# Wide cross-attention on eight cores: value products in 64x64 array tiles over two PSUM banks, and transposes placed ahead of the scores

## The chip, the cores and the metric

The kernel runs on one Trainium2 chip, on 8 cores. Each core has a matrix engine (PE, with its weight loads listed apart as PEld), a vector engine (DVE), a scalar engine (ACT), GpSimd (POOL) and a sync engine (SP) that issues the DMAs. Each engine runs its own instructions in order and meets the others at semaphores. The cores exchange nothing: each computes 8 of the 64 sequences. The metric is device time in microseconds (us) of the slowest core.

## What is computed

Four layers act on `x` (64 sequences of 64 tokens, 256 features) with a context of the same shape: two narrow attentions (16 heads of 16), an MLP, a channel attention, and then the part that matters here, two *wide* cross-attentions (16 heads of 128, one learned extra key and value per head), and an MLP. In the reference a wide layer is:

```python
kh = concat([kh, bias_k], axis=1);  vh = concat([vh, bias_v], axis=1)      # 64 keys + 1
logits = einsum('bqhk,bthk->bhqt', qh, kh) / sqrt(128)
ctx = einsum('bhqt,bthk->bqhk', softmax(logits), vh)
x = res + ctx.reshape(b, q, 16 * 128) @ wo + bo
```

Everything is in float32; large products are split into high and low parts, so that each costs three passes.

## The kernel before

A core holds 512 tokens in 4 tiles of 128, two sequences to a tile. The two wide layers (`i` = 0, 1; here the first and the second) each loop over the heads in **iterations** `it`, and the heads are staged one behind the other. What one head `h` goes through, engine by engine:

- PE `wide_query` (L819): 6 matmuls of 512 columns, into one PSUM bank; ACT `wide_read_query` (L1182) copies it to `q_wide` and frees the bank for the next query.
- PE `wide_score` (L833, matmuls at L844): 8 matmuls with 64 weight columns, which lie in two column halves of the array. The trace shows each float32 matmul as two records, so a score is 16 records.
- softmax: DVE `wide_shift` (L1556: maximum, subtraction), ACT `wide_exponent` (L1189), DVE `wide_invert_sums` (L1568), POOL `wide_normalise` (L1753), which writes `probs_wide`.
- PE `wide_turn` (L849, matmuls at L856): two 128x128 transposes of `probs_wide` into the lower half of `turn_bank`.
- ACT `wide_read_turned` (L1194): two copies of 64 rows each into the diagonal blocks of `probsT_wide`, whose other blocks POOL set to zero once (L1816).
- PE `wide_attend` (L860, matmuls at L866): 4 matmuls, one for each tile, 128 weight columns, 128 moving columns. Both sequences of a tile are contracted at once, and the zero blocks keep them apart.
- ACT `wide_head_high` (L1206) and DVE `wide_head_rest` (L1575) read the bank, add the learned value and make the high and low parts; the DVE part ends with `w_head_low`. "The remainder of head h" below is that moment.
- PE `wide_project` (L870, matmuls at L884): 12 matmuls with the output weights. In the second layer the later heads do only half of it in the loop, or none.

Between these, PE does **pieces** (`fill`): key and value projections of coming heads, from the table `FILL`: two pieces in each of the iterations 4 to 15 of the first layer; in the second layer one in iterations 0 and 2, two in 4, 5, 6 and 8, and none from 9 on. A piece is 1.4 us of PE work. Its result is read by ACT (key) or DVE (value) before the next piece may use the bank.

The order on PE in iteration `it` (L896) is: query of head it+1, score of head it, first piece, turn of head it-1, attend of head it-2, second piece, projection of head it-3. On ACT (L1214): read of the query, key piece, exponent of it, read of the turned it-1, high part of it-2. On DVE (L1590): shift of it, value piece, sums of it, remainder of it-2.

## Time and profile before

| | |
|---|---|
| Time, median of 3 runs | 431.91 us (431.47 to 432.11) |
| The profiled execution's own time | 431.01 us |
| Its span on the slowest core (core 1) | 429.0 us; cores 424.9 to 429.0 |
| PE busy | 404.4 us (94%), weight loads 351.8 us (82%) |
| DVE, ACT, POOL busy | 252.3 (59%), 245.2 (57%), 130.0 us (30%) |
| First wide layer | scores from 186.0 us on; second from 310.3 us on, last attend at 391.5 us |

The span runs from the first to the last instruction of the core; the device time has some 2 us around it. Line numbers (L866) are those of the kernel before. In a timeline row the first two numbers are the start and the length in us; rows of one engine that overlap are pipelined, so the cost of a group on PE is read from its start to the start of the next group, not from its length. An idle time in brackets names what ended it.

### The profile page before, as it was taken

The numbers are of one execution on the slowest core, as the hardware profiler recorded it, in microseconds if no ns is written. First come the engines' busy times: TensorE is split into PE (matmuls) and PEld (weight loads), VectorE is DVE, ScalarE is ACT, GpSimd is POOL, SyncE is SP. The second block draws the span as 40 slices with busy tenths as digits, with TensorE's granted clock in tenths as the row PEclk, the third lists the DMA queues.
The fourth block names the chain that finished last, engine by engine and source line by source line (L and its number), as shares of the span: only waits on it lengthen the run. The fifth ranks groups of instructions, "written<-read, shape, count | busy, mean of one in ns | idle before, by whom it ended". The sixth has DMA issues, their size and how long they took to land.

```text
span 429.0 us, 8257 instructions; the slowest of 8 cores (424.9 to 429.0 us)
## 1 busy us (share of the span) xinstructions
PE 404.4 (94%) x3170; PEld 351.8 (82%) x3170; DVE 252.3 (59%) x501; ACT 245.2 (57%) x458; POOL 130.0 (30%) x136
## 2 busy tenths in 40 slices
PE   6888999998999999899999999999899999999897
PEld 5776888787898766678988878898778888878897
DVE  6668678584757546656444553547364536566743
ACT  2767734835676455537554555355556454667662
POOL 3445232732140302326251451343035410111300
PEclk9689999999999999999999999999999999999999
DMA  6947050230124200503032053125110103011001
GB/s 173 281 125 197 2 147 1 42 108 2 50 63 141 93 2 0 196 2 112 15 122 75 2 174 121 56 97 156 64 51 0 50 2 95 34 70 51 0 2 50
DMA packets 9990, 32.41 MB, mean 76 GB/s; under 512 B 1312, under 2 KB 3168, under 8 KB 9952
## 3 DMA queue, kind: packets, MB, share of 16 engines
q1 hardware_dynamic: 9952, 31.88, 23.7%
q8 instruction: 26, 0.43, 0.4%
q14 instruction: 12, 0.10, 0.1%
HBM read 30.31 MB, written 0.52 MB: 72 GB/s over the span
## 4 chain that ended last, share of the span: by engine, by line
PE 61%; issue 17%; DVE 9%; POOL 5%; DMA 4%; ACT 2%; SPq 1%; POOLq 0%; DVEq 0%; ACTq 0%
PE bank L479 29%; PE bank L724 5%; PE bank L884 5%; PE bank L866 4%; PE bank L625 3%; PE bank L595 3%; DMA early_store<-in_ctxT 3%; PE bank L844 2%; POOL probs_wide L1758 2%; DVE x_norm L1329 2%; PE bank L779 2%; DMA chain_raw<-in_chain 1%; PE bank L463 1%; PE bank L856 1%; PE bank L605 1%
## 5 line engine op out<-in xcount | busy, mean ns | idle before, releaser
L1758 POOL TENSOR_TENSOR probs_wide<-exp_wide,inv_sum 128x256 f32<-128x256 f32 x32 | 21.5, 672 | 122.6 <-DVE inv_sum L1573 122.6
L1286 DVE TENSOR_TENSOR chain_lo<-chain_raw,chain_hi 128x1024 fp32r<-128x1024 f32 x28 | 44.2, 1588 | 12.3 <-ACT chain_hi L982 12.3
L1186 ACT ACTIVATE q_wide<-bank,columns 128x512 f32<-128x512 f32 x32 | 22.0, 686 | 37.6 <-PE bank L479 37.4
L479 PE MATMUL bank<-xT_hi,chain_hi 128*128 128x256 f32 (+1 forms) x148 | 39.0, 346 | 3.2 <-DVE chain_lo L1286 2.3
L479 PE MATMUL bank<-xT_lo,chain_hi 128*128 128x256 f32 (+1 forms) x148 | 37.2, 334 | 0.3 <-DVE xT_lo L1343 0.2
L479 PE MATMUL bank<-xT_hi,chain_lo 128*128 128x256 f32 (+1 forms) x148 | 36.8, 330 | 0.0
L982 ACT ACTIVATE chain_hi<-chain_raw 128x1024 fp32r<-128x1024 f32 x28 | 29.2, 1051 | 12.2 <-DMA chain_raw<-in_chain 8.5
L1561 DVE TENSOR_REDUCE row_max<-bank 128x4 f32<-128x260 f32 x32 | 13.6, 424 | 37.9 <-PE bank L844 37.9
L1715 POOL TENSOR_TENSOR kv_lo<-kv_raw,kv_hi 128x1024 fp32r<-128x1024 f32 x11 | 26.3, 2391 | 22.4 <-ACT kv_hi L988 22.2
L1694 POOL TENSOR_TENSOR rstd<-rstd,minus_half 128x2 f32<-128x2 f32 x14 | 10.2, 729 | 72.2 <-DVE rstd L1322 72.2
L479 PE MATMUL bank<-kv_hi,cT_hi 128*128 128x256 f32 x128 | 28.4, 304 | 3.0 <-DVE late_store L1300 0.9
L1579 DVE SCALAR_TENSOR_TENSOR head_lo<-bank,columns,head_hi 128x512 fp32r<-128x512 f32 x26 | 19.5, 751 | 19.1 <-ACT head_hi L1211 19.1
L884 PE MATMUL bank<-chain_hi,head_hi 128*128 128x256 f32 x104 | 30.0, 288 | 0.0
L884 PE MATMUL bank<-chain_lo,head_hi 128*128 128x256 f32 x104 | 29.1, 280 | 0.0
L884 PE MATMUL bank<-chain_hi,head_lo 128*128 128x256 f32 x104 | 29.1, 280 | 0.0
L1736 POOL TENSOR_TENSOR probs<-probs,row_max 128x512 f32<-128x512 f32 x16 | 17.7, 1106 | 35.5 <-DVE row_max L1395 35.5
L479 PEld LDWEIGHTS bank<-xT_lo,chain_hi 128*128 128x128 f32 x148 | 25.3, 193 | 3.6 <-DVE xT_lo L1343 0.9
L1202 ACT ACTIVATE probsT_wide<-bank 64x256 f32<-64x256 f32 x64 | 23.9, 374 | 7.5 <-PE bank L856 6.7
L479 PEld LDWEIGHTS bank<-xT_hi,chain_lo 128*128 128x128 f32 x148 | 25.4, 193 | 2.7
L479 PEld LDWEIGHTS bank<-xT_hi,chain_hi 128*128 128x128 f32 x148 | 23.4, 194 | 5.0 <-DVE chain_lo L1286 2.5
L1192 ACT ACTIVATE exp_wide<-exp_wide 128x260 f32<-128x260 f32 x32 | 13.4, 418 | 23.2 <-DVE exp_wide L1564 23.1
L479 PE MATMUL bank<-kv_lo,cT_hi 128*128 128x256 f32 x128 | 25.7, 282 | 0.0
(199 smaller groups left out, 1120.7 us busy)
## 6 DMA issues: line engine op xcount, KB each, us to landing
chain_raw<-in_chain SPq DMA_DIRECT2D x28, 512.0 KB, 3.9
kv_raw<-in_kv SPq DMA_DIRECT2D x11, 768.0 KB, 4.5
contexts<-in_kv SPq DMA_DIRECT2D x5, 768.0 KB, 5.0
v_there<-v_here SPq DMA_DIRECT2D x8, 128.0 KB, 3.6
rows<-in_rows SPq DMA_DIRECT2D x1, 640.0 KB, 10.1
contexts<-in_ctx SPq DMA_DIRECT2D x2, 256.0 KB, 3.4
x_norm<-in_xT SPq DMA_DIRECT2D x1, 512.0 KB, 8.1
early_store<-in_ctxT SPq DMA_DIRECT2D x1, 512.0 KB, 13.8
```

Source lines behind the costliest of these rows:

```text
L479: mm = pe.matmul(to, stationary(left, k), moving(right, k), start=(n == 0 and k == 0), stop=(n == len(parts) - 1 and k == depth - 1))
L724: mm = pe.matmul(bank[:, first:first + D], left[:, at % HIDDEN_DEPTH, i * HALF + t * P:i * HALF + (t + 1) * P], right[:, (2 * j + i) % 4, ...
L866: mm = pe.matmul(wide_head_bank(i, h)[:, t * P:(t + 1) * P], value_store(u)[:, t, h % 2 * WHD:(h % 2 + 1) * WHD], probsT_wide[:, h % 2, t, ...
L884: mm = pe.matmul(wide_out_banks[s][:, u * D:(u + 1) * D], left[:, t * P:(t + 1) * P], right[:, h % 4, :], start=(h == 0 and u == 0 and k = ...
L982: nc.scalar.activation(chain_hi[:, b % CHAIN_SLOTS, :], chain_raw[:, b % CHAIN_RAW, :], ACT.Identity).then_inc(chain_high, 1)
L1186: nc.scalar.activation(q_wide[:, h % 2, :], front[0][:, :], ACT.Identity, bias=col(f"bq_w{i}", h)).then_inc(front_read[0], 1)
L1202: nc.scalar.activation(probsT_wide[s, h % 2, :, s], turn_bank[s, 0:HALF].rearrange("p (t n) -> p t n", n=SEQ), ACT.Identity).then_inc(w_tu ...
L1286: nc.vector.tensor_tensor(chain_lo[:, at, :], chain_raw[:, b % CHAIN_RAW, :], chain_hi[:, at, :].bitcast(F32), ALU.subtract).then_inc(chai ...
L1579: nc.vector.scalar_tensor_tensor(out=low, in0=wide_head_bank(i, h)[:, :], scalar=col(f"bias_v_w{i}", h), in1=high.bitcast(F32), op0=ALU.ad ...
L1715: nc.gpsimd.tensor_tensor(kv_lo[:, at, :], raw_of(u)[:, 0:BLOCK], kv_hi[:, at, :].bitcast(F32), ALU.subtract).then_inc(kv_low, 1)
L1736: nc.gpsimd.tensor_tensor(probs[:, at, :, :], probs[:, at, :, :], top, ALU.subtract).then_inc(shifted, 1)
L1758: nc.gpsimd.tensor_tensor(probs_wide[:, h % 2, :, :], exp_wide[:, h % 2, :, 0:SEQ], inv, ALU.mult).then_inc(w_normed, 1)
```

## The change

`wide_attend` no longer contracts both sequences of a tile at once. Each of the 4 matmuls becomes four with 64 weight rows, 64 weight columns and 64 moving columns, one for each quarter of the array: rows `part` (the sequence) by columns `to` (half of the head's 128 features). The two sequences write to two banks: the lower half of the bank used before and the upper half of `turn_bank` (for the last head of the second layer two other banks). `probsT_wide` loses its zero blocks: one copy of 128x256 replaces two of 64x256, and the memset with its semaphore goes. The high part and the remainder of a head now take two instructions each, one per bank.

Since a bank that holds turned probabilities now also receives attended values, two waits are new on PE: `wide_turn` of head h also waits for the remainder of head h-2, and `wide_attend` of head h waits until head h+1 has been turned *and read*. The order changes with it: on PE the turn goes ahead of the first piece and of the score, and the attend follows the score directly; on ACT the read of the turned goes ahead of the key piece and the exponent; on DVE the value piece goes ahead of the shift. The last score of a layer now follows an attend. Late heads of the second layer, which alternated between two banks, no longer do, but for the last.

```diff
-            return kv_bank if i == 1 and h > LATE_HEADS and h % 2 else banks[7]
+            if i == 1 and h == HEADS - 1:
+                return kv_bank[:, 0:HALF], score_banks[0][:, 0:HALF]
+            return banks[7][:, 0:HALF], turn_bank[:, HALF:TOK]
...
             def wide_turn(i, h):
                 n = HEADS * i + h
                 pe.wait_ge(w_normed, n + 1)
-                wait_count(pe, w_turned_read, 2 * n)
+                wait_count(pe, w_turned_read, n)
+                wait_count(pe, w_head_low, n - 1)
...
-                pe.wait_ge(w_turned_read, 2 * (n + 1))
+                pe.wait_ge(w_turned_read, n + 1 if h == HEADS - 1 else n + 2)
                 pe.wait_ge(value_read, 2 * (u + 1))
-                wait_count(pe, w_head_low, n - 1 if i == 1 and h > LATE_HEADS else n)
+                wait_count(pe, w_head_low, n - 1 if i == 1 and h == HEADS - 1 else n)
                 for t in range(TILES):
-                    mm = pe.matmul(wide_head_bank(i, h)[:, t * P:(t + 1) * P], value_store(u)[:, t, h % 2 * WHD:(h % 2 + 1) * WHD],
-                                   probsT_wide[:, h % 2, t, :], start=True, stop=True)
+                    for to in HALVES:
+                        for bank, part in zip(wide_head_banks(i, h), HALVES):
+                            first = h % 2 * WHD + to.start
+                            mm = pe.matmul(bank[to, t * SEQ:(t + 1) * SEQ], value_store(u)[part, t, first:first + SEQ],
+                                           probsT_wide[part, h % 2, t * SEQ:(t + 1) * SEQ], start=True, stop=True)
...
-                    if it < HEADS - 1:
-                        wide_score(i, it)
-                    fill(f"wide{i}", it, pieces=slice(0, 1))
                     if 1 <= it < HEADS + 1:
                         late_projections(i, it, "turn")
                         wide_turn(i, it - 1)
+                    fill(f"wide{i}", it, pieces=slice(0, 1))
+                    if it < HEADS - 1:
+                        wide_score(i, it)
+                    if 2 <= it < HEADS + 1 or it == HEADS + 1 and i == 0:
+                        wide_attend(i, it - 2)
                     if it == HEADS - 2:
                         wide_score(i, HEADS - 1)
-                    if 2 <= it < HEADS + 1 or it == HEADS + 1 and i == 0:
-                        wide_attend(i, it - 2)
...
-                for s in HALVES:
-                    nc.scalar.activation(probsT_wide[s, h % 2, :, s],
-                                         turn_bank[s, 0:HALF].rearrange("p (t n) -> p t n", n=SEQ),
-                                         ACT.Identity).then_inc(w_turned_read, 1)
+                nc.scalar.activation(probsT_wide[:, h % 2, :], turn_bank[:, 0:HALF], ACT.Identity).then_inc(w_turned_read, 1)
...
-                nc.scalar.activation(wide_head(i, h)[0], wide_head_bank(i, h)[:, :], ACT.Identity,
-                                     bias=col(f"bias_v_w{i}", h)).then_inc(w_head_high, 1)
+                for j, bank in enumerate(wide_head_banks(i, h)):
+                    last = nc.scalar.activation(of_sequence(wide_head(i, h)[0], j), bank.rearrange("p (t n) -> p t n", n=SEQ),
+                                                ACT.Identity, bias=col(f"bias_v_w{i}", h))
+                last.then_inc(w_head_high, 1)
```

On PE, at the start of the first layer (iterations 1 and 2), this stood before; the rows of L479 are queries, L844 is a score, L856 a turn, L866 an attend:

```order
L479 MATMUL bank<-xT_hi,chain_hi 128x512 x2
L479 MATMUL bank<-xT_hi,chain_lo 128x512 x2
L479 MATMUL bank<-xT_lo,chain_hi 128x512 x2
L844 MATMUL bank<-early_store,q_wide 64x65 x8
L856 MATMUL bank<-ident,probs_wide 128x128 x2
L479 MATMUL bank<-xT_hi,chain_hi 128x512 x2
L479 MATMUL bank<-xT_hi,chain_lo 128x512 x2
L479 MATMUL bank<-xT_lo,chain_hi 128x512 x2
L844 MATMUL bank<-early_store,q_wide 64x65 x8
L856 MATMUL bank<-ident,probs_wide 128x128 x2
L866 MATMUL bank<-probsT_wide,early_store 128x128 x4
```

And this stands there on PE now (query, score, turn and attend are at L485, L850, L863 and L876):

```order
L485 MATMUL bank<-xT_hi,chain_hi 128x512 x2
L485 MATMUL bank<-xT_hi,chain_lo 128x512 x2
L485 MATMUL bank<-xT_lo,chain_hi 128x512 x2
L863 MATMUL bank<-ident,probs_wide 128x128 x2
L850 MATMUL bank<-early_store,q_wide 64x65 x8
L485 MATMUL bank<-xT_hi,chain_hi 128x512 x2
L485 MATMUL bank<-xT_hi,chain_lo 128x512 x2
L485 MATMUL bank<-xT_lo,chain_hi 128x512 x2
L863 MATMUL bank<-ident,probs_wide 128x128 x2
L850 MATMUL bank<-early_store,q_wide 64x65 x8
L876 MATMUL bank<-probsT_wide,early_store 64x64 x16
```

The turn of a head stood behind the next head's score; now it stands ahead of it.

On PE, an iteration of the first layer with a key piece on each side now reads (before, the score stood ahead of the first piece, and the turn behind it, next to the attend):

```order
L485 MATMUL bank<-xT_lo,chain_hi 128x512 x2
L863 MATMUL bank<-ident,probs_wide 128x128 x2
L485 MATMUL bank<-cT_hi,kv_hi 128x512 x2
L485 MATMUL bank<-cT_hi,kv_lo 128x512 x2
L485 MATMUL bank<-cT_lo,kv_hi 128x512 x2
L850 MATMUL bank<-late_store,q_wide 64x65 x8
L876 MATMUL bank<-probsT_wide,late_store 64x64 x16
L485 MATMUL bank<-cT_hi,kv_hi 128x512 x2
L485 MATMUL bank<-cT_hi,kv_lo 128x512 x2
L485 MATMUL bank<-cT_lo,kv_hi 128x512 x2
```

The score and the attend have come together, and the piece stands between a turn and the attend that waits for its read.

## Rows read from the trace of the kernel before

**Rows 1.** Page, part 1: busy us of each engine, share, instructions.

```profile
PE 404.4 (94%) x3170; PEld 351.8 (82%) x3170; DVE 252.3 (59%) x501; ACT 245.2 (57%) x458; POOL 130.0 (30%) x136
```

**Rows 2.** Timeline, second layer, an iteration without pieces, all engines: start, length.

```profile
362.65 0.73 PE L844 MATMUL bank<-early_store,q_wide 128*64 128x65 f32 x16
362.76 0.69 ACT L1186 ACTIVATE q_wide<-bank,columns 128x512 f32<-128x512 f32 x1 [2.59 <-PE bank L479]
...
364.35 0.42 ACT L1192 ACTIVATE exp_wide<-exp_wide 128x260 f32<-128x260 f32 x1 [0.90 <-DVE exp_wide L1564]
...
365.51 0.61 POOL L1758 TENSOR_TENSOR probs_wide<-exp_wide,inv_sum 128x256 f32<-128x256 f32 x1 [6.17 <-DVE inv_sum L1573]
...
367.35 0.74 PE L844 MATMUL bank<-early_store,q_wide 128*64 128x65 f32 x16
```

**Rows 3.** Chain that ended last, first layer, an iteration with pieces: start, length.

```profile
261.72 0.67 PE bank L844 x16
262.38 1.59 PE bank L479 x6
263.97 0.22 PE bank L856 x2
264.19 0.89 PE bank L866 x8
...
266.46 1.41 PE bank L884 x12
267.87 1.39 PE bank L479 x6
```

**Rows 4.** Timeline, narrow attention: records with 64 weight columns in one column half.

```profile
39.09 1.12 PE L625 MATMUL bank<-v_block,probsT 128*64 128x34 f32 x16
...
40.14 0.48 PE L595 MATMUL bank<-k_block,q_block 128*128 128x256 f32 x1
```

**Rows 5.** Groups by line and shape: count, busy us, mean ns of one.

```profile
L1414 DVE SCALAR_TENSOR_TENSOR headT_lo<-bank,columns,headT_hi 128x256 fp32r<-128x256 f32 x4 | 1.8, 480 | 2.9 <-ACT headT_hi L1084 2.9
L1084 ACT ACTIVATE headT_hi<-bank,columns 128x256 fp32r<-128x256 f32 x4 | 1.7, 470 | 1.4 <-PE bank L463 1.4
L1084 ACT ACTIVATE headT_hi<-bank 128x256 fp32r<-128x256 f32 x4 | 1.3, 382 | 0.5 <-PE bank L463 0.5
```

**Rows 6.** Timeline, start of the first layer.

```profile
186.03 0.73 PE L844 MATMUL bank<-early_store,q_wide 128*64 128x65 f32 x16
...
189.56 0.44 PE L856 MATMUL bank<-ident,probs_wide 128*128 128x128 f32 x2 [0.32 <-POOL probs_wide L1758]
...
196.65 0.36 PE L884 MATMUL bank<-chain_hi,head_hi 128*128 128x256 f32 x1
```

**Rows 7.** Timeline, start of the second layer.

```profile
310.33 0.73 PE L844 MATMUL bank<-early_store,q_wide 128*64 128x65 f32 x16
...
314.03 1.50 POOL L1758 TENSOR_TENSOR probs_wide<-exp_wide,inv_sum 128x256 f32<-128x256 f32 x1 [12.22 <-DVE inv_sum L1573]
...
323.90 0.36 PE L884 MATMUL bank<-chain_hi,head_hi 128*128 128x256 f32 x1
```

**Rows 8.** Timeline, first layer: a piece that waits for DVE.

```profile
257.23 0.50 PE L479 MATMUL bank<-kv_hi,cT_hi 128*128 128x256 f32 x2 [0.92 <-DVE late_store L1300]
```

**Rows 9.** Timeline, end of the second layer.

```profile
376.10 0.73 PE L844 MATMUL bank<-early_store,q_wide 128*64 128x65 f32 x16
...
380.12 0.74 PE L844 MATMUL bank<-early_store,q_wide 128*64 128x65 f32 x16
...
387.77 0.44 PE L856 MATMUL bank<-ident,probs_wide 128*128 128x128 f32 x2 [0.50 <-POOL probs_wide L1758]
...
391.50 1.16 PE L866 MATMUL bank<-probsT_wide,late_store 128*128 128x128 f32 x8
```

**Rows 10.** Timeline, end of the first layer.

```profile
289.12 0.38 PE L856 MATMUL bank<-ident,probs_wide 128*128 128x128 f32 x2
...
292.94 0.37 PE L884 MATMUL bank<-chain_hi,head_hi 128*128 128x256 f32 x1
```

More of the change, by code:

```diff
@@ L305, in bank_of_piece, with wide_head_banks, of_sequence @@
             return turn_bank if piece in IN_TURN_BANK else kv_bank
-        def wide_head_bank(i, h):
-            return kv_bank if i == 1 and h > LATE_HEADS and h % 2 else banks[7]
+        def wide_head_banks(i, h):
+            if i == 1 and h == HEADS - 1:
+                return kv_bank[:, 0:HALF], score_banks[0][:, 0:HALF]
+            return banks[7][:, 0:HALF], turn_bank[:, HALF:TOK]
+        def of_sequence(head, j):
+            return head.rearrange("p (t j n) -> p j t n", j=2, n=SEQ)[:, j]
         def wide_head(i, h):
@@ L357, in cross_attention_stack @@
                                        "turned_read"))
-        w_zeroed, w_attended, w_head_high, w_head_low, w_projected, side_full, side_added = (sem(f"wide_{s}") for s in (
-            "zeroed", "attended", "head_high", "head_low", "projected", "side_full", "side_added"))
+        w_attended, w_head_high, w_head_low, w_projected, side_full, side_added = (sem(f"wide_{s}") for s in (
+            "attended", "head_high", "head_low", "projected", "side_full", "side_added"))
         stored, preloaded = sem("stored"), sem("preloaded")
@@ L1578, in wide_head_rest @@
                 high, low = wide_head(i, h)
-                nc.vector.scalar_tensor_tensor(out=low, in0=wide_head_bank(i, h)[:, :], scalar=col(f"bias_v_w{i}", h),
-                                               in1=high.bitcast(F32), op0=ALU.add,
-                                               op1=ALU.subtract).then_inc(w_head_low, 1)
+                for j, bank in enumerate(wide_head_banks(i, h)):
+                    last = nc.vector.scalar_tensor_tensor(out=of_sequence(low, j), in0=bank.rearrange("p (t n) -> p t n", n=SEQ),
+                                                          scalar=col(f"bias_v_w{i}", h), in1=of_sequence(high.bitcast(F32), j),
+                                                          op0=ALU.add, op1=ALU.subtract)
+                last.then_inc(w_head_low, 1)
             def wide_add(i, r):
@@ L1592, in wide @@
                 for it in range(HEADS + 2):
+                    fill(f"wide{i}", it, pieces=slice(0, 1))
                     if it < HEADS - 1:
@@ L1597, in wide @@
                         wide_shift(i, HEADS - 1)
-                    fill(f"wide{i}", it, pieces=slice(0, 1))
                     if it < HEADS:
@@ L1814, in _ @@
             invert_deviation("x3", 0)
-            pool.wait_ge(normalised, 2 * NORMS.index("channel") + 2)
-            nc.gpsimd.memset(probsT_wide[:].rearrange("p a t n -> p (a t n)"), 0.0).then_inc(w_zeroed, 1)
             for slot in range(7, UNITS + 3):
```

10 lines of the change are left out of this document (4 added, 6 removed).

## The prediction

> **What bounds the kernel now.** The page's busy times come first: PE works 94% of the span, ACT, DVE and POOL far less [rows 1]. So ask what PE does in a wide layer, and what it waits for there. The chain that ended last answers for an iteration with pieces: score 0.67, piece 1.59, turn 0.22, attend 0.89, second piece (of 1.39 too), projection 1.41, query 1.39 us, one behind the other with no gap [rows 3]. There only PE time counts. The timeline of an iteration without pieces shows the other limit [rows 2]: from the score's start at 362.65 to the end of POOL's product at 366.12 pass 3.47 us, through DVE, ACT, DVE and POOL. The kernel before hides them, as the turn of a head stands behind the next head's score: score to score is 4.70 us. Where a layer starts there is less to hide them behind, and PE already waits for POOL at 189.56, 3.53 us behind the score [rows 6].
>
> **What the attend costs now and then.** Before: 0.89 us for 8 records [rows 3]. After: 32 records, 8 in each quarter of the array. Nothing in the trace uses a quarter, so I bound it. With 64 weight columns in one column half, 16 records take 1.05 us to the next group, change of mode included [rows 4]; (1.12 less the last record's 0.22) over 15 gaps is 60 ns a record. The score has 16 records and takes 0.67 us [rows 3]; at 60 ns, one behind the other, it would take 0.96, so its two column halves do run side by side. I take the same for the four quarters: 8 records deep, 8 x 0.06 = 0.48 us. Far ends: 16 deep 0.96, 32 deep 1.92.
>
> A group in another array mode also pays for the change. The piece behind the score takes 1.59 instead of 1.39, so a score costs 0.67 + 0.20 = 0.87 us, of which 0.48 are records and 0.39 the change in and the change out, some 0.2 each [rows 3]. Attend now follows score directly, so an iteration has three changes instead of two. The attend costs 0.48 + 0.2 = 0.68 against 0.89: **0.21 us saved a head**, 0.4 if the third change is free, 0 if it costs double.
>
> A rule of the Trainium skill would spoil this: TensorEngine Tiling (Array Packing), Instruction Overhead, says that each matmul has about 60 cycles of overhead on trn2 and that a dimension which is already small should not be tiled. At 2.4 GHz that is an estimate of 25 ns for each of 32 records, 0.8 us instead of 0.48, and an iteration would lose 0.1 instead of gaining 0.21, about 5 us more over the kernel than below. No row of before decides it, as the score's 16 records in 0.67 us are 42 ns apiece.
>
> **Part by part**, as differences to the profiled execution (431.0 us; the median of the runs is 0.9 above it).
>
> *1. Iterations with a piece on both sides*: 12 in the first layer, 4 in the second. The read of the turned probabilities happens under the first piece, the softmax under 5 us of work. 16 x 0.21 = **-3.4 us** (-6.4 to 0).
>
> *2. A value piece waits less.* At 257.23 PE had waited 0.92 us for DVE's read of a value piece, which stood behind the shift [rows 8]. DVE now reads ahead of the shift, whose two operations take some 0.9 us. **-0.7** (-0.9 to 0).
>
> *3. The layers' starts.* Iterations 1 to 3 have no projection in front of the turn and (first layer) no pieces, and the turn now stands ahead of the next score: the softmax of a head can hide only behind attend and query. First layer: turn 0 waits for the same product, 189.56 [rows 6]. Score 1 follows 0.31 later (0.22 and a change), at 189.87 (before: already done). Turn 1 then can't come before 189.87 + 3.5 = 193.4; the query in between ends at 192. Score 2 at 193.7. Turn 2 has two releases: the product at +3.5, and, newly, the remainder of head 0. The exponent ends 2.12 us behind a score's start [rows 2]; then ACT's two parts at 0.47 with bias and DVE's two at 0.48 [rows 5], with hand-over 0.03 each: 2.12 + 0.94 + 0.96 + 0.06 = 4.08. So turn 2 at 197.8, score 3 at 198.1, attend 0.6 behind it, projection 0.68 later: 199.4, against 196.65 [rows 6]: +2.7. Second layer: the first piece (1.45 with its change) now goes ahead of score 0, which moves from 310.33 to 311.8. Turn 0 at 311.8 + 3.5 + 0.9, since POOL's product took 1.50 instead of 0.61 there [rows 7, 2]: 316.2. Score 1 at 316.5, turn 1 at 320.0, piece and score 2 at 321.7, turn 2 at 325.8, projection at 326.1 + 1.28 = 327.4 against 323.90 [rows 7]: +3.5. Together **+6.2** (+3 to +7.5).
>
> *4. Iterations without pieces*, 7, 9 and 10 of the second layer. The attend waits for a read that begins only now: ACT first copies the query (0.69, from 0.11 behind where the next group starts [rows 2]), then the turned (0.38 without bias [rows 5]); attend can start 1.04 behind the score's start instead of 0.6. Then 0.68 + 1.41 + 1.39 + 0.31 to the next score: 4.83 against 4.70. 3 x 0.13 = **+0.4**. In 11 and 12 the projection is halved and the remainder ends last: 4.08 + 0.31 = 4.39 against 4.02 [rows 9]: **+0.7**.
>
> *5. The end of the second layer.* From 13 on there is no projection to fill with. Before, turn 14 came 387.77 - 380.12 = 7.65 behind score 13 [rows 9]. Now score 14 comes 4.39 behind it, and turn 14 some 4.55 behind that (DVE does the shift of head 15 first, 0.9, then sums and a remainder): 8.94, +1.3. Behind turn 14 stand read, attend 13, its two-part remainder, and only then turn 15: 0.38 + 0.4 + 0.07 + 0.68 + 1.9 = 3.5; then read and attend 14 (0.85 + 0.68) and half a projection (0.75): attend 15 5.8 behind turn 14, before 391.50 - 387.77 = 3.73 [rows 9]; the attend itself is 0.2 shorter. +1.9. The alternating banks that are gone were made for this place. Together **+3.2** (+1.5 to +4).
>
> *6. The end of the first layer*: turn 15 to the projection behind the last attend took 3.82 [rows 10]. Now read 0.85, attend 0.68, remainder 0.2 + 0.97 + 0.96, attend 0.68: 4.3. **+0.5**.
>
> *7. Nothing*: POOL's memset goes, on an engine that is 30% busy [rows 1]. ACT and DVE do a little less and a little more for each head, off the path but where named in 3 to 6.
>
> Sum: -3.4 - 0.7 + 6.2 + 0.4 + 0.7 + 3.2 + 0.5 = **+6.9**: 437.9 for the profiled execution, on the median 431.9 + 6.9 = 438.8. Since in 3 and 5 each wait is taken at its full length, I forecast 438.0.
>
> **Rivals.**
>
> *A. The quarters run two at a time.* This is also what a second rule of the skill gives (TensorE: Matmul & The Clock Gate, The mechanism): a weight load overlaps matmuls in flight only where the row group differs, so column halves would take turns. The score's 0.67 us for records that would take 0.96 in turn speaks against that rule here [rows 3, 4]. Price, whatever the reason: 16 deep, 0.48 us more in the 16 iterations of part 1, in three of part 4 and in three attends of the ends, 22 x 0.48 = +10.6: 448. (All one behind the other: 22 x 1.44 = 32 more, 470.)
>
> *B. It gets faster: PE's saved time counts and the waits hide.* The mechanism is the order: with turn and score adjacent, the softmax starts no later than before, and if the work behind a score (0.6 attend, 0.68, query 1.39: 2.7 us) covers it, parts 3 and 5 vanish. Then -3.4 - 0.7 + 1 = -3: 429, and 426 if the third change of mode is free. It decides at a latency of 2.7 us from score to released turn. Against it: 3.47 and 3.53 us in two places [rows 2, 6]. For it: the waits are my construction, and if they cost under 40% of it the sign turns.
>
> *C. No change*: the waits of parts 3 to 6 (11.0 together) cost 40% of that, and the rest comes as I take it: -4.1 + 4.4 = +0.3, within 0.2%.
>
> **How the numbers follow.** The forecast's mechanism (packed quarters, waits at starts and end) has 0.58 and reaches from 434 to 442; A has 0.11, all in turn 0.02; B 0.20; C 0.09. This kernel can be told from no change to about 0.2%, 0.9 us. Slower: 0.58 + 0.13 = 0.71, less 0.01 for the low edge: 0.70; same 0.08; faster 0.22. The range goes to 429 below (half of B is left out) and 446 above (A's 448 is left out, its lower half not): some 2 in 10 outside.
>
> **What would show each step.** Attend to the next group on PE: 0.6 to 0.7 us (packed), 1.1 (A), 2 (in turn). In iterations with pieces, score to score 7.3 instead of 7.54 us. PE idle ahead of turns 1 and 2 of both layers, ended by POOL's product or by DVE's remainder, 1 us or more each; the first layer's first projection some 2.7 us later than now, the second's 3.5 later, each relative to its score 0. From turn 14 to attend 15 some 5.8 us. The prediction would be wrong if ACT or DVE ran the split halves much faster than the rows for 128x256, if a quarter's records were shorter than 60 ns, or if PE turned out to wait in iterations with pieces.

## The result, and the profile after

| | before | after |
|---|---|---|
| Time, median | 431.69 us (430.92 to 432.11) | 442.41 us (441.81 to 443.63) |
| Profiled execution, span of its slowest core | 431.01, 429.0 us (core 1) | 441.81, 439.8 us (core 7) |
| Ratio | | 1.0254, 95% interval 1.0227 to 1.0281 |

The change costs 10.7 us. The forecast was 438.0 with a range of 429 to 446, and a chance of 0.70 for slower. In some executions the cores of one die or both show a lower granted clock and a longer time; the times and ratios below leave those out. The page after, part 1:

```profile
PE 404.0 (92%) x3938; PEld 345.4 (79%) x3938; DVE 258.5 (59%) x533; ACT 236.7 (54%) x458; POOL 128.8 (29%) x135
```

PE is as busy as before, 404 us [rows 1], in a span that is 10.8 us longer: what came is waiting. The attends are shorter, but the mean granted clock of the core on the page is 0.977 against 0.988, and at a lower clock a matmul counts longer (see the end of the second layer). Where the waiting sits is seen by cutting the span at marks that both kernels have: the start of a score (S), turn (T), attend (A) or projection (P) of a head. Each cell is the median over the eight cores of the time from one mark to the next (the cores agree within 0.1 us but for P3 to P12, T14 to A15 and A15 to the end); the last column is what the prediction's parts say for the stretch.

| stretch | before | after | difference | forecast |
|---|---|---|---|---|
| layer 1, S0 to P0 (start) | 10.62 | 13.34 | +2.72 | +2.7 |
| P0 to P3 (iterations 4 to 6) | 22.99 | 24.18 | +1.19 | -0.6 |
| P3 to P12 (7 to 15) | 68.08 | 67.17 | -0.91 | -2.6 |
| P12 to the projection behind A15 | 5.23 | 5.55 | +0.32 | +0.5 |
| on to S0 of layer 2 | 17.39 | 19.07 | +1.68 | +1.5 |
| layer 2, S0 to P0 | 13.57 | 14.77 | +1.20 | +2.0 |
| P0 to P6 (4 to 9) | 40.51 | 39.51 | -1.00 | -0.6 |
| P6 to S13 (10 to 12) | 15.72 | 16.40 | +0.68 | +0.8 |
| S13 to T14 | 7.64 | 8.65 | +1.01 | +1.3 |
| T14 to A15 | 3.72 | 6.94 | +3.22 | +2.1 |
| A15 to the end | 37.55 | 37.80 | +0.25 | -0.2 |
| sum | | | +10.4 | +6.9 |

**The start of the first layer**, timeline of core 7 (L850 score, L863 turn, L876 attend, L894 projection; compare [rows 6]):

```profile
185.01 0.73 PE L850 MATMUL bank<-early_store,q_wide 128*64 128x65 f32 x16
...
188.54 0.44 PE L863 MATMUL bank<-ident,probs_wide 128*128 128x128 f32 x2 [0.98 <-POOL probs_wide L1767]
...
192.44 0.44 PE L863 MATMUL bank<-ident,probs_wide 128*128 128x128 f32 x2 [1.22 <-POOL probs_wide L1767]
...
196.71 0.41 PE L863 MATMUL bank<-ident,probs_wide 128*128 128x128 f32 x2 [0.95 <-DVE head_lo L1587]
...
197.72 0.69 PE L876 MATMUL bank<-probsT_wide,early_store 64*64 64x64 f32 x32
198.34 0.38 PE L894 MATMUL bank<-chain_hi,head_hi 128*128 128x256 f32 x1
...
199.84 1.30 POOL L1713 TENSOR_TENSOR x<-x,rows 128x512 f32<-128x512 f32 x1
...
201.09 1.60 POOL L1767 TENSOR_TENSOR probs_wide<-exp_wide,inv_sum 128x256 f32<-128x256 f32 x1
202.74 0.44 PE L863 MATMUL bank<-ident,probs_wide 128*128 128x128 f32 x2 [1.38 <-POOL probs_wide L1767]
```

Turns 0 and 1 wait for POOL's product and turn 2 for the remainder of head 0; turn 1 comes 7.43 us behind score 0, turn 2 11.70. The attend's 32 records take 0.62 us to the next group (197.72 to 198.34). Turn 3 waits another 1.38 us, which no part of the prediction has: POOL first adds rows to x for 1.30 us, and the product behind that takes 1.60.

**The second layer** starts alike, but turn 0 comes 3.53 us behind score 0: the slow product of [rows 7] took 0.61 us this time.

```profile
316.52 0.74 PE L850 MATMUL bank<-early_store,q_wide 128*64 128x65 f32 x16
319.39 0.61 POOL L1767 TENSOR_TENSOR probs_wide<-exp_wide,inv_sum 128x256 f32<-128x256 f32 x1 [12.82 <-DVE inv_sum L1580]
320.05 0.44 PE L863 MATMUL bank<-ident,probs_wide 128*128 128x128 f32 x2 [1.21 <-POOL probs_wide L1767]
...
331.30 0.38 PE L894 MATMUL bank<-chain_hi,head_hi 128*128 128x256 f32 x1
```

**Iterations with pieces.** An undisturbed one takes 7.28 to 7.33 us (226.98 to 234.31), against 7.5 to 7.6 before. But where a new unit of keys and values begins, the first piece, which no longer has a score (0.67 us [rows 3]) ahead of it, waits for POOL:

```profile
226.98 0.73 PE L850 MATMUL bank<-late_store,q_wide 128*64 128x65 f32 x16
...
234.31 0.73 PE L850 MATMUL bank<-late_store,q_wide 128*64 128x65 f32 x16
...
247.22 0.38 PE L863 MATMUL bank<-ident,probs_wide 128*128 128x128 f32 x2
247.92 0.73 PE L485 MATMUL bank<-cT_hi,kv_hi 128*128 128x512 f32 x2 [0.31 <-POOL kv_lo L1724]
```

From this turn to the piece pass 0.70 instead of 0.14 us, three times in the first layer. In one iteration a late DMA of weights decides: ACT, which works in order, waits 3.13 us for it in front of the read of the turned, and PE 1.69 us for that read:

```profile
257.26 1.06 ACT L992 ACTIVATE chain_hi<-chain_raw 128x1024 fp32r<-128x1024 f32 x1 [3.13 <-DMA chain_raw<-in_chain]
...
259.22 0.69 PE L876 MATMUL bank<-probsT_wide,late_store 64*64 64x64 f32 x32 [1.69 <-ACT probsT_wide L1209]
```

This one is not the same on all cores: P7 to P12 takes 36.9 to 39.6 us after (core 7 is the worst) and 37.8 to 40.5 before, where core 2 is the worst. So both kernels are open to it. The medians of the table leave out its extremes, not the wait itself: from score 11 to score 12, where it lies, the median of the cores is 8.70 us after and 8.83 before, 1.4 and 1.3 more than an undisturbed iteration.

**Iterations without pieces** of the second layer: 4.71 us (before 4.70 to 4.73 [rows 2]). The wait for ACT's read of the turned is 0.17:

```profile
369.27 0.73 PE L850 MATMUL bank<-early_store,q_wide 128*64 128x65 f32 x16
370.18 0.69 PE L876 MATMUL bank<-probsT_wide,late_store 64*64 64x64 f32 x32 [0.17 <-ACT probsT_wide L1209]
...
373.98 0.73 PE L850 MATMUL bank<-early_store,q_wide 128*64 128x65 f32 x16
```

**The end of the second layer**, core 7 (compare [rows 9]):

```profile
387.20 0.73 PE L850 MATMUL bank<-early_store,q_wide 128*64 128x65 f32 x16
...
395.85 0.41 PE L863 MATMUL bank<-ident,probs_wide 128*128 128x128 f32 x2 [1.48 <-DVE kv_lo L1587]
396.73 1.08 PE L876 MATMUL bank<-probsT_wide,early_store 64*64 64x64 f32 x32 [0.47 <-ACT probsT_wide L1209]
399.76 0.65 PE L863 MATMUL bank<-ident,probs_wide 128*128 128x128 f32 x2 [0.37 <-DVE kv_lo L1587]
400.88 0.69 PE L876 MATMUL bank<-probsT_wide,late_store 64*64 64x64 f32 x32 [0.47 <-ACT probsT_wide L1209]
...
402.41 0.69 PE L876 MATMUL bank<-probsT_wide,late_store 64*64 64x64 f32 x32
```

Each turn waits for a remainder, each attend for a read. T14 to A15 is 6.0 us on cores 2 and 5, at a granted clock of 1.00, and 6.1 to 7.4 on the others, at 0.97 down to 0.59. The stretches by engine show it; this is core 0 (first line), and core 2 over the same steps (columns: length, then PE, PEld, DVE, ACT, POOL busy, granted clock, DMA share, GB/s):

```profile
389.60:397.70 8.10, 6.58 (x105) 5.30 (x108) 3.58 (x7) 3.69 (x8) 0.61 (x1) 0.61 0.20 67
```

```profile
394.90:401.60 6.70, 4.60 (x113) 3.64 (x113) 3.24 (x7) 3.70 (x8) 0.61 (x1) 1.00 0.13 35
```

Same waits (1.47 us ahead of turn 14 on both), but core 0 was granted 0.61 of the clock, which is the 1.2 GHz level for most of it, and core 2 all of it. PE's waits from the first score to the last attend, core 7, largest first (us in total, times, longest):

```profile
PE bank L863 <- POOL probs_wide L1767: 6.4, 6, 1.4
PE bank L876 <- ACT probsT_wide L1209: 3.8, 8, 1.7
PE bank L863 <- DVE kv_lo L1587: 3.1, 4, 1.5
PE bank L863 <- DVE head_lo L1587: 1.9, 2, 1.0
PE bank L485 <- POOL kv_lo L1724: 0.9, 3, 0.3
```

They come to 16.1 us; before, the largest of such waits were 1.7 (POOL's product, three times) and 0.9.

### The profile page after: what moved, and what is told of

Its sections match the earlier page's. It is cut to its first block, busy times and chain, and to the rows that moved or that the text cites. A ratio compares the mean times of both kernels' runs of the same rounds, so it can differ in the third digit from the quotient of the medians.

```text
span 439.8 us, 9824 instructions; the slowest of 8 cores (434.8 to 439.8 us)
## 1 busy us (share of the span) xinstructions
PE 404.0 (92%) x3938; PEld 345.4 (79%) x3938; DVE 258.5 (59%) x533; ACT 236.7 (54%) x458; POOL 128.8 (29%) x135
## 4 chain that ended last, share of the span: by engine, by line
PE 60%; DVE 13%; issue 11%; POOL 6%; ACT 6%; DMA 3%; SPq 0%; POOLq 0%; ACTq 0%; DVEq 0%
PE bank L485 29%; PE bank L894 5%; PE bank L730 5%; DMA chain_raw<-in_chain 3%; PE bank L631 3%; PE bank L601 3%; PE bank L876 3%; POOL kv_lo L1724 2%; PE bank L850 2%; DVE x_norm L1336 2%; PE bank L785 2%; DVE chain_lo L1293 2%; POOL probs_wide L1767 1%; ACT chain_hi L992 1%; PE bank L469 1%
## 5 line engine op out<-in xcount | busy, mean ns | idle before, releaser
L1767 POOL TENSOR_TENSOR probs_wide<-exp_wide,inv_sum 128x256 f32<-128x256 f32 x32 | 20.6, 645 | 137.3 <-DVE inv_sum L1580 137.3
L1293 DVE TENSOR_TENSOR chain_lo<-chain_raw,chain_hi 128x1024 fp32r<-128x1024 f32 x28 | 42.0, 1507 | 14.2 <-ACT chain_hi L992 13.9
L485 PE MATMUL bank<-xT_hi,chain_hi 128*128 128x256 f32 (+1 forms) x148 | 39.3, 347 | 3.5 <-DVE chain_lo L1293 2.6
L485 PE MATMUL bank<-xT_lo,chain_hi 128*128 128x256 f32 (+1 forms) x148 | 37.5, 335 | 0.5 <-DVE xT_lo L1350 0.2
L485 PE MATMUL bank<-xT_hi,chain_lo 128*128 128x256 f32 (+1 forms) x148 | 36.8, 331 | 0.0
L485 PE MATMUL bank<-kv_hi,cT_hi 128*128 128x256 f32 x128 | 28.9, 307 | 2.2 <-ACT late_store L1009 0.8
L894 PE MATMUL bank<-chain_hi,head_hi 128*128 128x256 f32 x104 | 30.2, 291 | 0.2 <-DVE head_lo L1587 0.2
L894 PE MATMUL bank<-chain_lo,head_hi 128*128 128x256 f32 x104 | 29.1, 280 | 0.0
L894 PE MATMUL bank<-chain_hi,head_lo 128*128 128x256 f32 x104 | 29.1, 280 | 0.0
L485 PEld LDWEIGHTS bank<-xT_lo,chain_hi 128*128 128x128 f32 x148 | 25.3, 193 | 4.2 <-DVE xT_lo L1350 0.9
L485 PEld LDWEIGHTS bank<-xT_hi,chain_hi 128*128 128x128 f32 x148 | 23.3, 193 | 5.8 <-DVE chain_lo L1293 2.8
L485 PEld LDWEIGHTS bank<-xT_hi,chain_lo 128*128 128x128 f32 x148 | 25.4, 193 | 2.7
L485 PE MATMUL bank<-kv_lo,cT_hi 128*128 128x256 f32 x128 | 26.1, 286 | 0.0
L485 PE MATMUL bank<-kv_hi,cT_lo 128*128 128x256 f32 x128 | 26.1, 286 | 0.0
L1587 DVE SCALAR_TENSOR_TENSOR head_lo<-bank,columns,head_hi 128x256 fp32r<-128x256 f32 x52 | 22.7, 479 | 5.4 <-ACT head_hi L1217 3.3
```

Source lines behind the costliest of these rows:

```text
L485: mm = pe.matmul(to, stationary(left, k), moving(right, k), start=(n == 0 and k == 0), stop=(n == len(parts) - 1 and k == depth - 1))
L894: mm = pe.matmul(wide_out_banks[s][:, u * D:(u + 1) * D], left[:, t * P:(t + 1) * P], right[:, h % 4, :], start=(h == 0 and u == 0 and k = ...
L1293: nc.vector.tensor_tensor(chain_lo[:, at, :], chain_raw[:, b % CHAIN_RAW, :], chain_hi[:, at, :].bitcast(F32), ALU.subtract).then_inc(chai ...
L1587: last = nc.vector.scalar_tensor_tensor(out=of_sequence(low, j), in0=bank.rearrange("p (t n) -> p t n", n=SEQ), scalar=col(f"bias_v_w{i}", ...
L1767: nc.gpsimd.tensor_tensor(probs_wide[:, h % 2, :, :], exp_wide[:, h % 2, :, 0:SEQ], inv, ALU.mult).then_inc(w_normed, 1)
```

## The experiments

Theory: the 64x64 attend saves what it was forecast to, and the loss comes from the order (turn ahead of piece and score), which lays bare softmax, POOL's queue and reads. Rival: the tiles themselves cost, by two banks with their waits and two-part remainders. A second question is how the four quarters share PE.

**What an attend costs: e3, e4, e12, e13.** All are the changed kernel with another loop in `wide_attend`:

```diff
-                for t in range(TILES):
-                    for to in HALVES:
-                        for bank, part in zip(wide_head_banks(i, h), HALVES):
```

```diff
+                for t in [*range(TILES), *range(TILES)]:
+                    for to in HALVES:
+                        for bank, part in zip(wide_head_banks(i, h), HALVES):
...
+                for to in HALVES:
+                    for bank, part in zip(wide_head_banks(i, h), HALVES):
+                        for t in range(TILES):
...
+                for bank, part in zip(wide_head_banks(i, h), HALVES):
+                    for t in range(TILES):
+                        for to in HALVES:
...
+                for to in HALVES:
+                    for t in range(TILES):
+                        for bank, part in zip(wide_head_banks(i, h), HALVES):
```

The first three lines stand in the changed kernel; behind them, in this order, those of e3, e4, e12 and e13.

> The changed kernel with each attend's 16 matmuls issued twice in a row (64 records instead of 32, the same values written again): prices a record without the changes of mode. If the 0.625 us are 0.48 of records (8 deep in each quarter, 60 ns each) and 0.15 to 0.2 of a mode change (my estimate): attend to the next group 1.1 us. If the change is free and a record costs 0.625/8: 1.25. If the first records hide behind the score: above 1.25.

> The changed kernel with the same 16 matmuls of an attend in another order: the four tiles of one quarter of the array one behind the other, then the next quarter, instead of the four quarters by turns. If quarters run side by side only where matmuls that follow each other use different quarters: 32 records nearly in turn, 1.2 to 1.9 us to the next group instead of 0.625, and the kernel 10 to 25 us longer. If each quarter has a queue of its own (rival): 0.63 to 0.7, no change.

> The changed kernel with the attend's 16 matmuls in a third order: all of one sequence (row half) first, with the two column halves by turns, then the other sequence. The attend by quarters in turn took 1.47 us to the next group, all four by turns 0.625, of which 0.16 remain when the records are doubled. If two column halves of the same rows run side by side (as the score's two column halves were taken to do): 16 deep at 58 ns, 0.93 + 0.16 = 1.1 us. If a weight load can be hidden only where the rows differ (rival, the skill's rule on row groups, TensorE: Matmul & The Clock Gate, The mechanism, from which this run's other estimate follows): 1.4 to 1.5, as in turn.

> The counterpart: the column half is the outer loop, and inside it the two sequences (row halves) by turns. If the four quarters are needed to reach 0.625: two at a time, 1.1 us. If turns between the two row halves are all that hides the weight loads (rival): 0.625 to 0.7, as with four.

The attend in the timelines of e3, e4, e12 and e13, one kernel each:

```profile
191.84 1.16 PE L876 MATMUL bank<-probsT_wide,early_store 64*64 64x64 f32 x64
```

```profile
193.38 1.54 PE L876 MATMUL bank<-probsT_wide,early_store 64*64 64x64 f32 x32
```

```profile
190.19 0.97 PE L876 MATMUL bank<-probsT_wide,early_store 64*64 64x64 f32 x32
```

```profile
193.66 0.98 PE L876 MATMUL bank<-probsT_wide,early_store 64*64 64x64 f32 x32
```

| neighbours in program order | to the next group | profiled execution |
|---|---|---|
| all four quarters by turns (changed kernel) | 0.625 us | 441.81 us |
| two column halves by turns (e12) | 0.905 | 448.51 |
| two row halves by turns (e13) | 0.905 | 447.14 |
| one quarter at a time (e4) | 1.468 | 461.84 |
| all four by turns, twice as many records (e3) | 1.092 | 451.47 |

Doubling adds 0.467 us: 32 records by turns cost 0.467, 58 ns in each quarter 8 deep, and the change of mode the other 0.16. This is the prediction's 0.48 + 0.2. In e4 the same 16 matmuls cost the kernel 20 us more than in the changed order: quarters run side by side only if neighbours in the program use different ones. Column halves do so as well as row halves, 0.905 both. That is less than the 1.1 us expected of e12 and e13, which took 58 ns a record whatever runs beside it. If the change of mode costs 0.16 in each order, a record takes 58 ns with four quarters by turns (8 deep), 47 with two (16 deep) and 41 in turn (32 deep). The Trainium skill's rule that a weight load overlaps matmuls in flight only where the row group differs (TensorE: Matmul & The Clock Gate, The mechanism) is not borne out by e12, which by the rival of its expectation it would have put at e4's time. The Trainium skill's 60 cycles per matmul (TensorEngine Tiling (Array Packing), Instruction Overhead), taken for each record as the prediction took them, are not borne out here, as 0.467 us for 32 records is 15 ns each, against the estimate of 25; taken for each of the program's 16 matmuls, 29 ns each, they are not contradicted. The Trainium skill also has it that tiles work independently and that a change of mode drains the array (TensorEngine Tiling (Array Packing), Key Properties). The 0.625 against 1.468 us agrees with the first; the 0.16 fits the second, but no run shows what it is spent on.

**The order alone: e1.** The kernel before with the three loops over `it` (PE, ACT, DVE) of the changed kernel, and nothing else.

> The kernel before with the changed order of PE, ACT and DVE, and nothing else: the attend keeps its 128x128 matmuls, zero blocks, single bank and one-part remainder, and the two new waits are absent. If the order is what costs (my theory): from score 0 of the first layer to its first projection 13.1 us instead of 10.62 (turns 1 and 2 still wait for the softmax of a score that now stands behind them; only the wait for a remainder is gone, 13.34 in the changed kernel), the three iterations behind it 24.2 instead of 23.0, the first piece ahead of score 0 of the second layer again 1.7 us, iterations with pieces 7.55 each as before, but with a wait of some 0.5 at each new unit of keys and values; the end of the second layer, which keeps its alternating banks, 3.7 to 4.2 from turn 14 to attend 15. In all +8 us, about 440. If instead the tiles with their two banks and waits are what costs (rival): starts near 10.6 to 11.5, in all 432 to 434.

Measured: 441.28 us, ratio 1.0196 (1.0167 to 1.0226). S0 to P0 13.29, P0 to P3 24.71, on to S0 of layer 2 18.83, S0 to P0 there 14.72, T14 to A15 5.00. Its first layer, core 3:

```profile
190.16 0.44 PE L856 MATMUL bank<-ident,probs_wide 128*128 128x128 f32 x2 [0.99 <-POOL probs_wide L1758]
...
194.07 0.44 PE L856 MATMUL bank<-ident,probs_wide 128*128 128x128 f32 x2 [1.22 <-POOL probs_wide L1758]
...
197.97 0.44 PE L856 MATMUL bank<-ident,probs_wide 128*128 128x128 f32 x2 [0.32 <-POOL probs_wide L1758]
```

The starts' loss is here without one tile: the new wait of turn 2 for the remainder ends only 0.4 us after the softmax would have. So the order alone costs some 8.5 of the 10.7 us; the tiles give back some in the middle and lose it at the end (T14 to A15 1.9 us longer than here).

**The tiles with the turn back behind the score: e2.** On PE, with ACT's exponent and DVE's shift ahead of the piece's read again:

```diff
+                    if it < HEADS - 1:
+                        wide_score(i, it)
                     if 1 <= it < HEADS + 1:
                         late_projections(i, it, "turn")
                         wide_turn(i, it - 1)
                     fill(f"wide{i}", it, pieces=slice(0, 1))
-                    if it < HEADS - 1:
-                        wide_score(i, it)
+                    if it == HEADS - 2:
+                        wide_score(i, HEADS - 1)
...
+                    if not FILL.get((f"wide{i}", it)):
+                        project()
                     if 2 <= it < HEADS + 1 or it == HEADS + 1 and i == 0:
                         wide_attend(i, it - 2)
...
+                    if FILL.get((f"wide{i}", it)):
+                        project()
                     fill(f"wide{i}", it, pieces=slice(1, None))
```

(`project()` holds the projection of head it-3 that stood at the iteration's end.)

> The changed kernel (64x64 tiles, two banks, both new waits, two-part remainder) with the turn put back behind the score and ahead of the first piece, the attend behind that piece and, where an iteration has no pieces, behind the projection; ACT does the exponent ahead of the key piece, DVE the shift ahead of the value piece. If the order is what costs: first layer from score 0 to projection 0 at most 10.6, the three iterations behind it at most 23, the second layer's score 0 back by 1.7; attend 0.625 as in the changed kernel, and score and attend, now apart, pay one more change of mode (0.1 to 0.2), so that iterations with pieces take 7.3 to 7.5; the second layer's end stays 3 to 4 us longer than before. In all 430 to 433, some 10 below the changed kernel. If the tiles, banks and waits cost (rival): 438 or more.

Measured: 435.82 us, ratio 1.0086 (1.0056 to 1.0116); S0 to P0 10.11, P0 to P3 21.93, S0 to P0 of layer 2 12.72. Core 7:

```profile
188.79 0.44 PE L863 MATMUL bank<-ident,probs_wide 128*128 128x128 f32 x2 [0.33 <-POOL probs_wide L1773]
...
191.37 0.44 PE L863 MATMUL bank<-ident,probs_wide 128*128 128x128 f32 x2
...
195.16 0.44 PE L863 MATMUL bank<-ident,probs_wide 128*128 128x128 f32 x2
195.35 0.36 PE L894 MATMUL bank<-chain_hi,head_hi 128*128 128x256 f32 x1
```

Turns 1 and 2 wait for nothing, in the very kernel with the tiles, banks and waits: the theory holds for the starts. (It is read from the turns: in e2 a projection stands ahead of the attend or of the second piece, so P0 and P3 come earlier by these.) With score and attend apart, most iterations with pieces take 7.37 to 7.53 us, as expected. The total missed the expected 430 to 433 by the first layer's end, which the expectation had not counted: no query follows there, and the projection stands ahead of the attend. From the layer's last score to S0 of layer 2 pass 34.2 us on core 0, before 31.0.

**POOL's queue: e5, and e9 as its counterpart.** The changed kernel (e5) and the kernel before (e9) with

```diff
-place_splits("kv", 6, "wide0", [2, 5, 6, 9, 10, 13, 14, 17])
+place_splits("kv", 6, "wide0", [2, 4, 6, 8, 10, 12, 14, 17])
...
-                    if it in (1, 2):
-                        add_row(f"wide{i}", it - 1)
+                    if it in (7, 8):
+                        add_row(f"wide{i}", it - 7)
```

> The changed kernel with two moves off PE, which show in different stages. POOL adds the layer's bias rows to x in iterations 7 and 8 instead of 1 and 2, where the addition stands ahead of the product that turn 3 waits for; and every second unit of keys and values of the first layer is split an iteration earlier. If PE's waits there come from POOL's queue, which the earlier turn and the earlier first piece no longer hide: the three iterations behind the first projection take 22.8 us instead of 24.18, the four behind those 29.3 instead of 29.84, and the next five lose 0.55 too; in all 2.5 below the changed kernel, 440. If the waits come from elsewhere (the remainder, the DMA): these stages stay as they are, 442.

> The kernel before (128x128 attend, its order) with POOL's two moves alone: rows added in iterations 7 and 8, every second unit of keys and values split an iteration earlier. If these moves only take back what the changed order laid bare: the three iterations behind the first projection 23.0 and the four behind those 30.3 as before, and only the stretch with the value piece that waits shortens, from 37.8 by about 1: 430.5 to 431.5, no difference to be told. If they are worth as much there as in the changed kernel (2.2 + 0.6 + 1.4 us): 427.

e5: 437.03 us, ratio 1.0131 (1.0109 to 1.0154), 5 us below the changed kernel, twice the 2.5 expected. P0 to P3 falls to 22.01, P3 to P7 from 29.84 to 29.22, and P7 to P12 from 37.33 to 35.93, now within 0.02 on all cores (the DMA's long waits are gone there); in the second layer P0 to P3 goes from 22.85 to 22.24. Turn 3 no longer waits; core 1:

```profile
200.04 0.61 POOL L1767 TENSOR_TENSOR probs_wide<-exp_wide,inv_sum 128x256 f32<-128x256 f32 x1
...
201.37 0.38 PE L863 MATMUL bank<-ident,probs_wide 128*128 128x128 f32 x2
```

The two moves were not run apart; only rows are moved in the second layer.

e9: 430.25 us, ratio 0.9972 (0.9947 to 0.9996), worth 1.2 us. There P0 to P3 gains 0.2, P3 to P7 nothing, and P7 to P12, which had been expected to shorten by 1, takes 38.0, now on all cores. So the waits for POOL were covered before, and the order uncovered them. Of the 1.4 us that e5 gains in P7 to P12, 1.1 are the iteration with the late DMA (score 11 to score 12 falls from 8.70 to 7.61). The waits for POOL are what the prediction had not seen: it gave iterations with pieces a gain of 0.21 each and no new wait.

**The end: e7.** The changed kernel, with heads 13 to 15 of the second layer in banks of their own:

```diff
+            if i == 1 and h == HEADS - 3:
+                return kv_bank[:, 0:HALF], front[0][:, 0:HALF]
+            if i == 1 and h == HEADS - 2:
+                return banks[7][:, 0:HALF], score_banks[0][:, 0:HALF]
             if i == 1 and h == HEADS - 1:
-                return kv_bank[:, 0:HALF], score_banks[0][:, 0:HALF]
+                return kv_bank[:, 0:HALF], score_banks[1][:, 0:HALF]
...
```

(With this the waits for the shared bank go for these heads.)

> The changed kernel, but heads 13 and 14 of the second layer also get banks of their own (13: the piece bank and the query bank, 14: the usual bank and the first score bank, 15: the piece bank and the second score bank), so that turn 15 no longer waits for the remainder of head 13, nor attend 14 for that of head 13, nor attend 13 for the read of turn 14. If the end is long by those waits: turn 14 to attend 15 falls from 6 to 7.4 us to about 4.5, all else as in the changed kernel: 440. If it is long by the two-part reads on ACT and DVE or by the clock: 6 us or more, 442.

Measured: 439.15 us, ratio 1.0158 (1.0129 to 1.0187); T14 to A15 4.46, and but for the stretch of the late DMA all before it as in the changed kernel. Core 4 (L867 is the turn, L880 the attend):

```profile
394.51 0.41 PE L867 MATMUL bank<-ident,probs_wide 128*128 128x128 f32 x2 [1.48 <-DVE kv_lo L1591]
394.85 0.69 PE L880 MATMUL bank<-probsT_wide,early_store 64*64 64x64 f32 x32
...
397.07 0.44 PE L867 MATMUL bank<-ident,probs_wide 128*128 128x128 f32 x2 [0.62 <-POOL probs_wide L1771]
...
398.97 0.69 PE L880 MATMUL bank<-probsT_wide,late_store 64*64 64x64 f32 x32
```

The attend comes 0.34 behind turn 14 instead of 0.88, turn 15 waits for POOL instead of a remainder: of the 3.2 us by which T14 to A15 had grown, the shared bank, with the lower clock that came behind its waits, cost 2.5. What the other 0.7 are was not tested.

**Each order where it pays: e8, e10, e11.** `turn_first` picks the changed order or that of e2; e10 is e8 with the ends mended; e11 is e10 with the old 128x128 attend and its banks. All have e5's two moves. e8 has e7's banks and attends head 13 ahead of turn 14; the last five lines are e10's banks, and e10 also attends head 14 ahead of turn 15.

```diff
+TURN_FIRST = [range(4, 16), (4, 5, 6, 8)]
...
+                    if turn_first:
+                        turn()
+                        fill(f"wide{i}", it, pieces=slice(0, 1))
                     if it < HEADS - 1:
                         wide_score(i, it)
...
+                    if not turn_first:
+                        turn()
+                        fill(f"wide{i}", it, pieces=slice(0, 1))
...
+OWN_BANKS = HEADS - 4
...
+            if i == 0 and h == HEADS - 1:
+                return score_banks[0][:, 0:HALF], score_banks[1][:, 0:HALF]
+            if i == 1 and h >= OWN_BANKS:
+                return (banks[7], kv_bank)[h % 2][:, 0:HALF], (front[0], score_banks[0])[h % 2][:, 0:HALF]
```

> The 64x64 tiles where they pay: the changed order only in iterations with a piece on each side (4 to 15 of the first layer; 4, 5, 6 and 8 of the second), the turn behind the score in all others, with the projection between the turn and the attend; the late banks of the run on the tail, head 13 attended ahead of turn 14, and POOL's two moves. If the tiles gain 0.25 a head and the losses are waits that the order lays bare: iterations with pieces 7.3, starts as in the run with the turn behind the score (10.1, 21.9 and 12.7 us), the end of the first layer and the gap between the layers as before the change, from score 13 to turn 14 8.0 and on to attend 15 4.2; in all 427 to 429, under the kernel before by some 1%. If two banks and two-part remainders cost by themselves (rival): 432 or more.

> The mixed order with the two ends mended. First layer: attend 14 ahead of the last full projection again, and head 15 in the two score banks, so that attend 15 doesn't wait for the remainder of head 14. Second layer: heads 12 to 15 alternate between two pairs of banks (the usual one with the query bank, the piece bank with the first score bank), so that turns 14 and 15 wait for no remainder; attend 13 ahead of turn 14, attend 14 ahead of turn 15, and ACT's exponent of head 15 ahead of its read of turn 14. If what was left over in the mixed order is waits at the ends: from attend 14 to the first layer's last projection 2.2 to 2.6 us, from score 13 of the second layer to attend 15 10 to 10.5 us (before the change 11.4, mixed 14.1); in all 425 to 427.5, 1% under the kernel before. If the ends are bound by the two-part reads on ACT and DVE: they stay above 12 us and the kernel at 430.

> The mixed order with mended ends and POOL's two moves, but with the attend of the kernel before: 4 matmuls of 128x128 on zero blocks, one bank, one-part remainder, and the late heads' two alternating banks; the new waits are absent. What remains against the run with tiles is their own worth. If PE's time counts in the 16 iterations with a piece on each side: there the attend takes 0.91 beside a score instead of 0.625, 16 x 0.29 = 4.6 us, and the iterations without pieces, where read and remainder ended last, come out even or a little shorter; in all 429 to 431, against 425.9 with tiles. If the order alone made the mixed kernel faster (rival): 426.

| | time | ratio (95%) |
|---|---|---|
| e8, mixed | 431.68 | 0.9995 (0.9973 to 1.0016) |
| e10, ends mended | 425.87 | 0.9858 (0.9834 to 0.9881) |
| e11, as e10, old attend | 429.62 | 0.9947 (0.9930 to 0.9963) |

e8 missed its 427 to 429. Its iterations with pieces take 7.28 to 7.34 us, but for two of 7.6, and S0 to P0 is as in e2 in both layers, but the ends were still long: P12 to S0 of layer 2 25.1 us (before 22.6) and S13 to A15 14.1 (before 11.4). e10 mends both: 23.2 and 10.8. Its last heads, core 2 (L867 is the turn, L882 the attend):

```profile
383.48 0.44 PE L867 MATMUL bank<-ident,probs_wide 128*128 128x128 f32 x2 [0.22 <-POOL probs_wide L1810]
...
384.56 0.69 PE L882 MATMUL bank<-probsT_wide,late_store 64*64 64x64 f32 x32
385.18 0.44 PE L867 MATMUL bank<-ident,probs_wide 128*128 128x128 f32 x2
...
386.26 0.69 PE L882 MATMUL bank<-probsT_wide,late_store 64*64 64x64 f32 x32
```

From turn 14 to attend 15 pass 2.78 us. e10 is faster than both kernels, 1.4% under the one before. Against e11 it shows what the tiles are worth with their banks and two-part reads, 3.8 us: an iteration with pieces takes 7.33 us in e10 and 7.61 in e11, in the same order. Not all of the 16 iterations keep it: from S0 on, e10 is 2.3 us ahead at P12 of the first layer and 0.4 at P6 of the second, where 12 and 4 times 0.28 would be 3.4 and 1.1. Behind a score, the attend takes 0.914 us to the next group in the old form (e1) and 0.625 in the new.

## Why the prediction was right, and where it was wrong

- *The attend*: 0.68 predicted, 0.625 measured (0.467 + 0.16). Rival A (two quarters at a time, 1.1 us) fell. It would have held in another loop order: e12 and e13 show what it would have cost an attend, 0.28 us rather than 0.48. The prediction did not see that the order of the loops decides. Its ground for packing did not carry either, and here it had luck: it took 60 ns as the price of a record in turn, so that the score's 42 ns seemed to show column halves side by side, but in e4 an attend's records in turn came at 41 ns.
- *Part 3, the starts*: +6.2 predicted. Measured +5.6, as +2.72 in the first layer and +1.68 + 1.20 in the second. Turn 1 was forecast 7.37 us behind score 0 and turn 2 11.77; they came at 7.43 and 11.70. In the second layer the 0.9 us for POOL's slow product was too much: it took 0.61 there.
- *Parts 1 and 2, iterations with pieces*: here the sum failed. An undisturbed iteration gains some 0.27, a little more than said, but the step "16 x 0.21" takes every one as undisturbed and names only the read and the softmax as moved. But the turn, moved ahead, now also waits where POOL adds rows, and the first piece where POOL splits keys and values. For P0 to P12 and P0 to P6 of layer 2 the parts say -3.8; measured is -0.7. e5 gets 5 us of the 10.7 back by two moves on POOL, and e9 shows that they are worth 1.2 in the old order; with them in both kernels, these stretches gain 5.6. Part 2's 0.7 did not come: the late weights hold up score 11 to score 12 by 1.4 us after and 1.3 before, now through the read of the turned on ACT.
- *Part 4*: +1.1 predicted, +0.5 measured. In iterations 7, 9 and 10 the attend starts 0.91 behind the score, not 1.04, and they came out even; 11 and 12 take 4.25 us instead of 4.02, where 4.39 was said.
- *Part 5, the end*: +3.2 predicted, +4.2 measured (+1.01, +3.22). On cores 2 and 5, at full clock, T14 to A15 is 6.0, near the 5.8 forecast; the rest goes with the lower clock, which the prediction had nowhere. e7 confirms the mechanism.
- *Part 6*: +0.5 predicted, +0.3 measured.
- *Rivals B and C* fell with parts 3 and 5. B's condition, that 2.7 us cover the softmax, fails at 3.5 us. That the result lies inside the range is partly luck: the forecast's own mechanism reached to 442, and 442.4 lies above that. The range went to 446 for rival A, which fell; what filled it was POOL.

## What to carry to other kernels

A step that moves ahead on PE takes its waits with it: list for the moved instruction every producer's queue, what stands ahead of that producer's result in its own order (here POOL's rows and splits), and how much cover remains, also in those iterations where only a gain is expected. Packed tiles pay only if neighbouring matmuls use different quarters and if PE is what ends last; put them next to another group in a small array mode there, and leave the safer order where there is little work to hide behind. Where two results share a bank, every reuse becomes a wait, and banks that fall idle near a loop's end are the cheap cure.

## What the runs showed of the hardware that was not expected

- Row halves and column halves of the array pack alike: 0.905 us for an attend with either by turns, 0.625 with all four, 1.468 in turn.
- POOL's product of 128x256 took 1.60 us at 201.09, where DVE worked on weights from 200.88 on, and 0.61 at 200.04 in e5. Before, it took 1.60 at the same place and hid. That DVE's work is the cause was not tested.
- Two cores with the same program and the same 1.47 us wait ahead of turn 14 differed in the clock that followed, 0.61 and 1.00. Over the eight cores T14 to A15 follows the clock: 5.96 us at 1.00, 6.56 at 0.74, 7.41 at 0.59. What decides the clock stays open. The kernel with the ends mended leaves PE fewer such waits.
